# Product keys: activations by token, multiplied into the summed weights on GpSimd before the turn, ScalarE copies the turned product

## The edit

The product with the 50 rows is now made with tokens on the partitions (`xd` and `act_t` are 128 tokens by 50). GpSimd adds the last two halves (`all`) and multiplies by the gelu values (`gw`), both 128 by 50. TensorE transposes `gw` in one transpose, where it had used two matmuls against the identity. VectorE's `weigh` is gone; ScalarE copies the transposed product from PSUM (`keep_weights`), behind the two exponentials of the next turn and ahead of `copy_out`.

```diff
-        act_t = [s.sb(f"act_t{b}", [CAND, D]) for b in range(3)]
+        act_t = [s.sb(f"act_t{b}", [D, CAND]) for b in range(3)]
...
                     if n >= 2:
-                        pool.wait_ge(S["wt_ready"], n - 1)
+                        pool.wait_ge(S["added"], n - 1)
                     P.tensor_tensor(B["pair"][:], B["quarter"][:, 0:PK_HEADS // 4, :], B["quarter"][:, PK_HEADS // 4:, :],
                                     ALU.add).then_inc(S["paired"], 1)
+                    pool.wait_ge(S["paired"], n + 1)
+                    if n >= 2:
+                        pool.wait_ge(S["gw_ready"], n - 1)
+                    P.tensor_tensor(B["all"][:], B["pair"][:, 0, :], B["pair"][:, 1, :], ALU.add).then_inc(S["added"], 1)
+                    pool.wait_ge(S["added"], n + 1)
+                    pool.wait_ge(S["gelu_ready"], n + 1)
+                    if n >= 2:
+                        pool.wait_ge(S["wt_ready"], n - 1)
+                    P.tensor_tensor(B["gw"][:], B["all"][:], act_t[n % 3][:], ALU.mult).then_inc(S["gw_ready"], 1)
...
-                    nc.tensor.matmul(xd_ps[:, 0:D], w[:, NSIM:], xn[:, tile(n)], start=True, stop=True,
+                    nc.tensor.matmul(xd_ps[:, 0:CAND], xn[:, tile(n)], w[:, NSIM:], start=True, stop=True,
                                      skip_group_check=True).then_inc(S["xd_ready"], 1)
 
                 def turn_weights(n):
-                    pe.wait_ge(S["paired"], n + 1)
+                    pe.wait_ge(S["gw_ready"], n + 1)
...
-                    for g in range(PK_HEADS // 4):
-                        mm = nc.tensor.matmul(wt_ps[:, 0:D], buf[n % 2]["pair"][:, g, :], ident[:], start=(g == 0),
-                                              stop=(g == PK_HEADS // 4 - 1), skip_group_check=True)
-                    mm.then_inc(S["wt_ready"], 1)
+                    nc.tensor.transpose(wt_ps[:, 0:D], buf[n % 2]["gw"][:], ident[:]).then_inc(S["wt_ready"], 1)
...
-                        act.wait_ge(S["gwt_ready"], n - 2)
-                    nc.scalar.activation(act_t[n % 3][:], xd_ps[:, 0:D], ACT.Gelu).then_inc(S["gelu_ready"], 1)
+                        act.wait_ge(S["gw_ready"], n - 2)
+                    nc.scalar.activation(act_t[n % 3][:], xd_ps[:, 0:CAND], ACT.Gelu).then_inc(S["gelu_ready"], 1)
+
+                def keep_weights(n):
+                    act.wait_ge(S["wt_ready"], n + 1)
+                    if n >= 2:
+                        act.wait_ge(S["out_ready"], n - 1)
+                    nc.scalar.activation(buf[n % 2]["gwt"][:], wt_ps[:, 0:D], ACT.Copy).then_inc(S["gwt_ready"], 1)
...
                     nc.scalar.activation(B["others"][:], B["others"][:], ACT.Exp).then_inc(S["others_ready"], 1)
                     if n:
+                        keep_weights(n - 1)
                         copy_out(n - 1)
...
+                keep_weights(TT - 1)
                 copy_out(TT - 1)
...
-                def weigh(n):
-                    dve.wait_ge(S["wt_ready"], n + 1)
-                    dve.wait_ge(S["gelu_ready"], n + 1)
-                    if n >= 2:
-                        dve.wait_ge(S["out_ready"], n - 1)
-                    V.tensor_tensor(buf[n % 2]["gwt"][:], wt_ps[:, 0:D], act_t[n % 3][:],
-                                    ALU.mult).then_inc(S["gwt_ready"], 1)
...
-                    if n:
-                        weigh(n - 1)
...
-                weigh(TT - 1)
```

More of the change, by code:

```diff
@@ L913, in product_keys @@
                 shifted=[D, PK_HEADS, CAND], others=[D, PK_HEADS, CAND], masked=[D, PK_HEADS, CAND],
-                scaled=[D, PK_HEADS, CAND], quarter=[D, PK_HEADS // 2, CAND], pair=[D, PK_HEADS // 4, CAND],
+                scaled=[D, PK_HEADS, CAND], quarter=[D, PK_HEADS // 2, CAND], pair=[D, PK_HEADS // 4, CAND], all=[D, CAND], gw=[D, CAND],
                 total=[D, PK_HEADS], inverse=[D, PK_HEADS], gwt=[CAND, D]).items()})
         sim_ps = s.ps("sim", [D, GROUPS, N_KEYS])
-        xd_ps, wide_ps = s.ps("xd", [CAND, CH]), s.ps("wt", [D, CH])
+        xd_ps, wide_ps = s.ps("xd", [D, CH]), s.ps("wt", [D, CH])
         wt_ps = wide_ps[0:CAND, :]
@@ L922, in product_keys @@
                                    "cand_ready gelu_ready top_b cut_b top_c cut_c shifted exp_ready lowered others_ready masked "
-                                   "total inverse scaled quartered paired wt_ready gwt_ready out_ready copied stored "
+                                   "total inverse scaled quartered paired added gw_ready wt_ready gwt_ready out_ready copied stored "
                                    "eps_set centre_set nred_ready q_gamma_ready mixer_ready mixer_stored x_ready u_ready xu_stored "
```

## The program it belongs to

```python
q = (x @ W_q).reshape(b, n, 2, HEADS, DIM_KEY).transpose(2, 0, 1, 3, 4)
sim = jnp.einsum('pbnhd,hkpd->pbnhk', q, keys)
sx, ix = jax.lax.top_k(sim[0], TOPK)
sy, iy = jax.lax.top_k(sim[1], TOPK)
all_scores = (sx[..., :, None] + sy[..., None, :]).reshape(b, n, HEADS, TOPK * TOPK)
scores, pk_idx = jax.lax.top_k(all_scores, TOPK)      # indices below 256: places among the ranks
w_down = down_embed[pk_idx]
w_up = up_embed[pk_idx]
h = jnp.einsum('bnd,bnhkd->bnhk', x, w_down)
h = jax.nn.gelu(h, approximate=False)
h = jax.nn.softmax(scores, axis=-1) * h
return jnp.einsum('bnhk,bnhkd->bnd', h, w_up)
```

## Baseline

| | |
|---|---|
| time, median of 3 | 1627.68 us |
| profiled execution: time, span | 1627.09 us, 1625.3 us |
| VectorE busy in 1500 to 1520, 1540 to 1560, 1580 to 1600 us | 19.47, 19.69, 19.69 of 20 us |
| GpSimd busy in the same stretches | 10.87, 7.86, 7.46 of 20 us |
| ScalarE busy in the same stretches | 10.80, 5.78, 6.26 of 20 us |
| VectorE's waits from 1400 us on | masked weights 5.0 us (2), turned weights 3.3 us (1), the root of `deviation` 0.9 us (1, in turn 3) |
| a turn of the loop late in the stage (start of `scale` to the next) | 1585.68 to 1599.18, 13.5 us |
| last turn: transpose of the weights on TensorE | 4 instructions, 1.09 us |

### Profiler output for the unedited kernel

The page is one execution under the profiler, slowest core; times in us unless marked ns, Lnnn a source line. Parts: engine busy times, 40 slices in busy tenths (PEclk is TensorE's granted clock), DMA queues, the critical chain, the costliest instruction groups (busy, mean ns, idle before and its releaser), DMA issues. The chain is left out here.

```text
span 1625.3 us, 30697 instructions
## 1 busy us (share of the span) xinstructions
PE 1179.2 (73%) x6943; PEld 723.2 (44%) x6948; DVE 1319.6 (81%) x7002; ACT 708.6 (44%) x1884; POOL 887.6 (55%) x1502
## 2 busy tenths in 40 slices
PE   4679986678777877879777777777777775555442
PEld 2134432233332322324667667666667674233221
DVE  4644465699998998975788888888888886899996
ACT  3522276655556456422533333333333333444431
POOL 1000001599898998974365656656566562344444
PEclk9879998679889898889555555555555556566655
DMA  3012121000000000007300000000000000000000
GB/s 94 7 30 68 49 60 31 10 0 1 1 0 0 1 1 0 1 16 137 40 0 6 3 3 6 0 6 0 6 6 0 6 0 7 2 4 6 6 6 7
DMA packets 75384, 25.60 MB, mean 16 GB/s; under 512 B 56916, under 2 KB 72775, under 8 KB 75111
## 3 DMA queue, kind: packets, MB, share of 16 engines
q1 hardware_dynamic: 75318, 24.93, 7.0%
HBM read 20.47 MB, written 4.19 MB: 15 GB/s over the span
## 5 line engine op out<-in xcount | busy, mean ns | idle before, releaser
L2605 DVE TENSOR_TENSOR_SCAN ls_st<-ls_a,ls_carry,ls_b_ps 128x512 f32<-128x512 f32 x192 | 233.9, 1256 | 27.2 <-ACT ls_a L2518 27.2
L2418 POOL TENSOR_TENSOR ls_qs<-ls_st,ls_qq 128x1024 f32<-128x1024 f32 x96 | 225.7, 2361 | 34.4 <-DVE ls_st L2605 19.4
L1985 ACT ACTIVATE tc_wb<-tc_state_ps 128x34 f32<-128x34 f32 x257 | 51.4, 200 | 323.8 <-PE tc_state_ps L1973 323.1
L2457 PE MATMUL ls_y_ps<-ls_qs,top_ident 128*128 128x512 f32 x384 | 186.6, 633 | 6.8 <-POOL ls_qs L2418 6.8
L2405 POOL TENSOR_TENSOR ls_a<-ls_sig,ls_nk 128x1024 f32<-128x1024 f32 x72 | 169.5, 2354 | 9.6 <-ACT ls_nk L2503 9.6
L2518 ACT ACTIVATE ls_a<-ls_a 128x1024 f32<-128x1024 f32 x96 | 100.9, 1055 | 160.9 <-POOL ls_a L2405 126.8
L1973 PE MATMUL tc_state_ps<-l1t_grad,l1t_up 128*64 128x17 f32 x1024 | 164.2, 268 | 0.0
L1973 PEld LDWEIGHTS tc_state_ps<-l1t_grad,l1t_up 128*64 128x64 f32 x1024 | 153.7, 227 | 0.0
L1961 PE MATMUL tc_p_ps<-tc_wb,l1t_ab 128*64 128x17 f32 x512 | 93.3, 263 | 75.5 <-DVE tc_wb L2061 72.5
L1821 POOL COPY l1t_raw<-l1t_kT 128x32 f32 (+1 forms) x65 | 13.7, 211 | 216.7 <-PE tc_state_ps L1973 216.7
L2457 PEld LDWEIGHTS ls_y_ps<-ls_qs,top_ident 128*128 128x128 f32 x384 | 80.6, 212 | 114.6 <-issue 98.4
(11 more groups left out here) (449 smaller groups left out, 3551.3 us busy)
## 6 DMA issues: line engine op xcount, KB each, us to landing
l_moe_w<-in_moe_w SPq DMA_DIRECT2D x34, 192.0 KB, 2.3
turned_scratch<-l1t_token SPq DMA_DIRECT2D x8, 256.0 KB, 3.6
l1t_rows<-turned_scratch SPq DMA_DIRECT2D x8, 256.0 KB, 5.4
emb_ids_i<-in_ids SPq DMA_DIRECT2D x1, 1024.0 KB, 5.1
l1t_raw<-in_cos SPq DMA_DIRECT2D x4, 256.0 KB, 3.6
l1t_tokens<-in_sin SPq DMA_DIRECT2D x4, 256.0 KB, 4.7
hidden_scratch<-l1t_zbar SPq DMA_DIRECT2D x8, 128.0 KB, 3.2
l1t_tokens<-hidden_scratch SPq DMA_DIRECT2D x8, 128.0 KB, 2.1
```

The costliest lines, as they stand in the source:

```text
L2418: nc.gpsimd.tensor_tensor(qs[n % QS][:], st[n % ST][:], qq[:, 2 * p:2 * p + 2, :], ALU.mult).then_inc(S["qs_ready"], 1)
L2457: mm = nc.tensor.matmul(y_ps[:], ident[:], qs[n % QS][:, j, :], start=False, stop=(p == PAIRS_N - 1 and j == 1))
L2605: V.tensor_tensor_scan(st[n % ST][:, j, :], a_[p][:, j, :], b_ps[:, j, :], carry[:, k % NT, 2 * p + j:2 * p + j + 1], ALU.mult, ALU.add).t ...
```

## Expected

VectorE was taken to bound the product-key loop, 19.7 of every 20 us busy. The terms -2.6 + 4.4 + 0.2 + 0.65 + 0.1 gave +2.8 us; with ScalarE perhaps a little later, 1630.8 us, range 1626.0 to 1633.5.

## On the chip

The edit hardly moved the run time (+0.37%).

The changed kernel takes 1632.35 us (median of seven runs, 1630.72 to 1636.14) against 1625.44 us for the kernel before in the same comparison (seven runs, 1624.08 to 1629.89). The ratio is 1.0037 with a 95% interval of 1.0022 to 1.0051: slower by about 6 us, between 3.6 and 8.3. The profiled execution took 1632.35 us with a span of 1629.9 us, 4.6 us more than the span before. GpSimd is busy 9.8 us longer (897.4 against 887.6), VectorE 2.2 us less (1317.4 against 1319.6).

A forecast was written before the change was run, and what follows sets the result against it.

The forecast's parts named there:

- VectorE as the bound, 0.20 us a turn: Product-key loop: without `weigh` VectorE's next instruction starts 0.20 us sooner; 13 of 15 turns count, 2.6 us gained.
- The delay of turns 3 and 7: `make_out` waits for ScalarE's copy behind both exponentials; `project` and the root come about 2.2 us later per turn, 4.4 lost.
- Turn 2, turn 14 and the tail: Losses: 0.2 us at turn 2's variance, 0.65 from GpSimd's additions delaying turn 14's masked weights, 0.1 in the last turn.
- The other side: Turns 3 and 7: if VectorE's root is not held up, only -2.6 + 0.75 remains, giving 1625.8 us.

## Looking back

### Why the prediction was right in direction and cause, and short in size

**The cause.** The kernel is slower because ScalarE's copy of the turned weights stands behind two exponentials that it has nothing to do with, and TensorE and ScalarE work in the order written. With the copy moved ahead of the exponentials, and all else of the change kept, the kernel took 1626.10 us, 0.9997 of the kernel before (0.9986 to 1.0009). With that copy put behind the exponentials in the old kernel, without any of the new GpSimd work, it took 1629.73 us, 1.0028 of it (1.0015 to 1.0040). The path is: second exponential, copy, `make_out` (the product with the output rows), `down` (the product with the 50 rows), `project` (the product for the attention layer's closing norm), the root of `deviation` on ScalarE, VectorE. Only turns 3 and 7 have a `project` that VectorE needs in the same turn, and they lost 2.86 and 3.64 us.

**VectorE as the bound, 0.20 us a turn.** The prediction said that a turn shrinks by the distance to the next start and not by the 274 ns busy. That held: in turns 9 to 13 the change gave 0.17 to 0.19 us each. But it counted 13 such turns, turns 3 and 7 among them. In those two VectorE waits for the root, so an instruction less ahead of the wait gives nothing; 11 turns remain, 2.2 us and not 2.6.

**The delay of turns 3 and 7, the step that was too small.** It was put at 2.2 us in each and measured 2.86 and 3.64. The table follows turn 7, in us after the start of `scale`. Beside the changed kernel it has the delay in two variants: the old kernel with the copy alone put behind the exponentials, and the changed kernel with the copy done by VectorE.

| turn 7 | before | after | later by | predicted | copy alone | VectorE copies |
|---|---|---|---|---|---|---|
| second exponential ends | 7.98 | 8.70 | 0.72 | 0.4 | 0.01 | 0.70 |
| `make_out` starts | 6.11 | 8.91 | 2.80 | 2.5 | 2.09 | 0.71 |
| `project` starts | 7.47 | 10.82 | 3.35 | 2.2 | 2.77 | 1.26 |
| root starts | 13.42 | 17.06 | 3.64 | 2.2 | 2.81 | 1.54 |

The copy's place delays `make_out` by 2.09 us, just what the prediction had without GpSimd's part (2.5 less 0.4). Three other things were off. First, GpSimd's two instructions (274 and 292 ns) pushed the exponentials back by 0.72 us: their own length and the gaps of 0.07 and 0.09 us ahead of them. The prediction put 0.4 here, although it took 0.65 for the same two instructions at turn 14. Second, `down` was to give back 0.3 us with 50 columns in place of 128. Its instruction has a median of 417 ns against 421 before, and from `down` to `project` it is 0.46 us against 0.53. Third, TensorE ran slower, which the prediction did not have: from `make_out` to `project` 1.91 us against 1.36, and `project` itself 3.74 against 3.46. Before, `make_out` had come after 1.76 us of idling:

```profile
1506.36 0.49 PE L1126 MATMUL pk_out_ps<-top_xn,top_ident 128*128 128x128 f32 x2 [1.76 <-DVE pk_gwt L1395]
```

The windows over these instructions of turn 7 give TensorE's busy time, instructions and, as the number after them, the granted clock (0.50 is the lower of its two levels, 1.00 the higher). Before:

```profile
1506.30:1511.20 4.90, 4.82 (x14) 0.65 0.05 13
```

After:

```profile
1510.70:1516.50 5.80, 5.75 (x15) 0.50 0.04 11
```

and with the copy ahead of the exponentials:

```profile
1504.00:1509.20 5.20, 3.25 (x14) 1.00 0.01 3
```

At 0.50 the whole burst ran at the lower level, 1.2 GHz, after TensorE had been idle for 5.46 us; before, after 1.76 us, part of the burst ran at the higher level. The Trainium skill ("TensorE: Matmul & The Clock Gate", "Part 1: The HAM clock gate") calls the slow clock the default state, which activity releases; these rows agree. In turn 3 TensorE was slow already before (`project` 3.78 us, 3.72 after), and there the delay hardly grew on the way, 2.80 us at `make_out` and 2.85 at the root.

**Where luck helped.** The prediction put the kernel 3.1 us above the time before; the measured difference is 6.0 us (3.6 to 8.3), about twice that. The predicted 1630.8 us still lies close to the measured 1632.35, because it was counted from 1627.68 us, and the kernel before took 1625.44 in the comparison. Nor was "slower by over 0.2%" its first choice: it had 0.45, and "within 0.2%" 0.47.

**Turn 2, turn 14 and the tail.** Put at 0.2, 0.65 and 0.1 us. VectorE waited 0.2 us for turn 2's variance; turn 14 became 0.58 us longer; the tail from the last `scale` to the last copy went from 5.09 to 5.11 us, since one transpose (0.41 in place of 1.09) pays for GpSimd's two instructions.

**What the prediction did not have.** Turns 1, 4 and 8 became 0.44 us shorter, not 0.2. Each has a small VectorE multiplication of 128x4 elements that collides less with GpSimd, which now comes later: it takes 592 ns in the mean of the three, against 843. With VectorE copying and GpSimd's new work kept, it took 577 ns and these turns gave 0.26 us; with the ScalarE copy alone it stayed at 840 and they gave 0.19. The two gains add up to the 0.44.

**The other side.** The prediction gave 1.9 us under the kernel before if the copy got in early enough not to hold up the root. That is what moving the copy ahead brought about: the waits for the root went away, and the loop of the profiled execution was 2.48 us shorter. In the times the gain is not shown: 1626.10 us, 0.9997 of the kernel before (0.9986 to 1.0009).

**GpSimd's share.** It is the smaller one and it is real. With VectorE doing the copy and GpSimd's new work kept, the kernel took 1629.43 us, 1.0015 of the kernel before (1.0004 to 1.0027), with turns 3 and 7 longer by 0.79 and 1.54 us. With GpSimd's old work and the copy alone behind the exponentials they were longer by 2.33 and 2.80. At `make_out` of turn 7 the two shares add up to the changed kernel's delay, 0.71 + 2.09 = 2.80 us. Over the whole turn they come to more than its 3.64 us, because TensorE's slower matmuls are in both.

The trace of the changed kernel accounts for 4.6 us and the times show 6.0 (3.6 to 8.3); the difference is within the spread of the runs, and the profiled execution of the kernel before, 1627.09 us, was a slower one than its median.

### What to carry to other kernels

A short instruction moved to a less busy engine takes on the place that it gets in that engine's order: ask what stands ahead of it there, what waits behind it, and whether in any turn the busy engine needs that chain's result before the turn ends. Here 0.19 us a turn was gained in most turns and some 3 us lost in each of the two turns whose chain had no slack; the turns that differ from the rest show it, the average turn does not. Placed where its input is ready, ahead of the exponentials, the same copy cost nothing that the times show (1626.10 us, 0.9997 of the kernel before).

### What the runs showed of the hardware

An elementwise VectorE instruction with two SBUF inputs took much longer beside GpSimd. The 128x512 add of turn 7 took 1.00 us before, starting 0.82 us into a GpSimd add of the same size:

```profile
1504.29 1.27 POOL L957 TENSOR_TENSOR l1t_rows<-l1t_rows 128x512 f32<-128x512 f32 x1
...
1505.11 1.00 DVE L1318 TENSOR_TENSOR l1t_raw<-l1t_rows,l1t_qT 128x512 f32<-128x512 f32 x1
```

It took 1.72 us after, starting 0.08 us into GpSimd's (1506.70 against 1506.62), and ended 0.54 us after it. In the same trace a VectorE multiplication of that size at 1500.35, with GpSimd idle, took 0.69 us. GpSimd's next instruction, beside the end of the add, took 1.31 us where the same one took 0.86 in turn 14. The small multiplication of turn 8 shows it most plainly. Before:

```profile
1522.28 0.86 POOL L986 TENSOR_TENSOR pk_others<-pk_left,pk_top 128x400 f32<-128x400 f32 x1
1522.32 0.84 DVE L1341 TENSOR_TENSOR pk_nmr<-pk_nm,pk_rh 128x4 f32<-128x4 f32 x1
```

After:

```profile
1527.25 0.86 POOL L978 TENSOR_TENSOR pk_shifted<-pk_cand,pk_top 128x400 f32<-128x400 f32 x1
1527.55 0.58 DVE L1355 TENSOR_TENSOR pk_nmr<-pk_nm,pk_rh 128x4 f32<-128x4 f32 x1
```

Either time it ended 0.02 us after GpSimd's instruction, however early it had started. The Trainium skill ("SBUF — State Buffer", "Terms" and "Who interferes with whom") says that such a VectorE instruction contends with GpSimd's reads, and that the shared pair of ports is an exclusive lock on which the loser waits; the times agree with waiting out the other's instruction. So a shift of 0.7 us in GpSimd's schedule changed VectorE's durations in both directions, and with VectorE doing the copy it did so too (1.70 us and 577 ns).

A matmul instruction for 50 moving columns instead of 128 was no shorter here, 417 against 421 ns in the median. The operands had changed places, so the load of the weights ahead of it grew with their columns, from 158 ns for 50 to 286 for 128; which of the two set the pace was not tested.
